# Clamp of the norms on ScalarE as relu and bias, negated maxima left in PSUM, rope and squares reading query and key units from two alternating PSUM banks

**Trace summary.** One profiled execution on the slowest core, in us unless ns is written; L12 is line 12 of the kernel. 1 busy time (PEld: TensorE's weight loads), 2 busy tenths in 40 slices (PEclk: granted clock), 3 DMA queues, 4 the chain that ended last, 5 costly groups with the idle time before them and its releaser, 6 DMA issues. The chain is left out here.

```text
span 5579.7 us, 143092 instructions
## 1 busy us (share of the span) xinstructions
PE 4987.9 (89%) x45920; PEld 3500.7 (63%) x45920; DVE 4869.3 (87%) x10385; ACT 3957.2 (71%) x12306; POOL 2751.3 (49%) x2605
## 2 busy tenths in 40 slices
PE   8999999978988888989888888889898898888897
PEld 5666666656666666666666666666666666666665
DVE  7888888879988898989889898989898898989897
ACT  3444444457777787878777777878787777878785
POOL 5555555545544444554444444445444454545443
PEclk9999999989999999999999999999999999999998
DMA  1000000001111111111111111111111111111111
GB/s 43 3 3 3 3 2 3 3 30 42 37 42 35 45 47 38 42 38 42 46 39 37 42 35 52 40 38 42 38 42 45 39 37 42 35 49 39 38 40 51
DMA packets 106210, 190.43 MB, mean 34 GB/s; under 512 B 20064, under 2 KB 26976, under 8 KB 105056
## 3 DMA queue, kind: packets, MB, share of 16 engines
q1 hardware_dynamic: 105440, 180.50, 11.9%
HBM read 25.23 MB, written 4.19 MB: 5 GB/s over the span
## 5 line engine op out<-in xcount | busy, mean ns | idle before, releaser
L1026 ACT ACTIVATE pr<-SB,nms,inv 128x96 f32<-128x96 f32 x3072 | 1281.0, 426 | 172.6 <-DVE nms L1173 82.5
L734 POOL TENSOR_TENSOR pr<-pr,rs 128x384 f32<-128x384 f32 x768 | 634.8, 827 | 1544.7 <-DVE rs L1182 1544.7
L718 POOL TENSOR_TENSOR rot<-rot,t 128x512 f32<-128x512 f32 x768 | 996.8, 1298 | 7.7 <-DVE t L1134 7.7
L780 PE MATMUL Q<-whi,xs_hi 128*128 (+1 forms) x1152 | 630.4, 547 | 242.0 <-issue 99.8
L1132 DVE TENSOR_TENSOR rot<-raw,tab 128x512 f32<-128x512 f32 x768 | 675.1, 879 | 118.6 <-ACT raw L990 118.6
L723 POOL TENSOR_TENSOR rot<-rot,inv 128x512 f32<-128x512 f32 x384 | 400.5, 1043 | 644.6 <-ACT inv L1002 644.6
L1026 ACT ACTIVATION_READ_ACCUMULATOR pr<-SB,nms,inv 128x1 f32 x3072 | 610.6, 199 | 0.0
L990 ACT COPY raw<-Q 128x512 f32<-128x512 f32 x768 | 453.3, 590 | 176.2 <-PE Q L782 175.6
L1134 DVE TENSOR_TENSOR t<-raw,tab 128x512 f32<-128x512 f32 x768 | 563.6, 734 | 0.0
L824 PE MATMUL OB<-prT,v 96*64 96x64 f32 x12288 | 548.4, 234 | 0.6 <-ACT prT L1042 0.6
L796 PE MATMUL TB<-ident,rot 128*128 128x128 f32 x3072 | 542.3, 303 | 3.3 <-POOL rot L723 3.3
(11 more groups left out here) (139 smaller groups left out, 11321.8 us busy)
## 6 DMA issues: line engine op xcount, KB each, us to landing
v<-vt SPq DMA_DIRECT2D x384, 192.0 KB, 2.6
v<-vt SPq DMA_DIRECT2D x384, 128.0 KB, 2.4
v<-vt SPq DMA_DIRECT2D x288, 64.0 KB, 2.0
stage<-in_next SPq DMA_DIRECT2D x47, 224.0 KB, 2.6
v<-vz SPq DMA_DIRECT2D x96, 64.0 KB, 1.9
fw<-in_fw SPq DMA_DIRECT2D x6, 537.0 KB, 3.7
wo<-in_wo SPq DMA_DIRECT2D x6, 512.0 KB, 4.8
x_scratch<-x1s SPq DMA_DIRECT2D x8, 256.0 KB, 2.0
```

What stands on the lines that cost most here:

```text
L718: pool.tensor_tensor(rot[:, c, :], rot[:, c, :], t2[:, c % 2, :], ALU.add).then_inc(S["rot0"], 1)
L734: pool.tensor_tensor(pr[:, k % 2, :, :], pr[:, k % 2, :, :], rs[:, k % 2, :].unsqueeze(2).to_broadcast([P, 4, KEYS]), ALU.mult).then_inc(S ...
L780: pe.matmul(dst, hi, whi[:, cols], start=True, stop=False)
L1026: nc.scalar.activation(pr[:, k % 2, unit, :], SH[:, h, j * KEYS:(j + 1) * KEYS], ACT.Exp, bias=nms[:, k % 2, unit:unit + 1], scale=inv[:, ...
```

**Timings so far.**

| what | value |
|---|---|
| time, median of 3 runs | 5570.17 us |
| profiled execution, its own time | 5581.45 us |
| profiled execution, span | 5579.7 us |
| TensorE matmul (PE) busy | 4987.9 us, 89% |
| VectorE (DVE) busy | 4869.3 us, 87% |
| ScalarE (ACT) busy | 3957.2 us, 71% |
| GpSimd (POOL) busy | 2751.3 us, 49% |
| granted TensorE clock, mean | 0.953 |

**Reference program.**

```python
# x is 8 x 512 x 128, float32
x = x + layernorm(talking_heads_attention(layernorm(x)))   # first stage, 16 heads of 8
y = layernorm(x)
for i in range(6):                                         # second stage, 16 heads of 64, window 32
    y = attn_layer(shift_tokens(y), Wqkv[i], q_scale[i], k_scale[i], Wo[i]) + y
    y = ffn_layer(shift_tokens(y), ln_g[i], ln_b[i], W1[i], b1[i], W2[i], b2[i]) + y
x = x + layernorm(y)

def attn_layer(x, Wqkv, qs, ks, Wo):
    q, k, v = split_heads(x @ Wqkv)
    q = q / maximum(norm(q, per head), 1e-12) * qs
    k = k / maximum(norm(k, per head), 1e-12) * ks
    q = q * cos * scale + rotate_half(q) * sin * scale      # tables by position
    k = k * cos / scale + rotate_half(k) * sin / scale
    sim = where(mask, -max_float, 8 * q @ k.T)              # each 32 queries see 64 keys
    return merge_heads(softmax(sim) @ v) @ Wo

def ffn_layer(x, g, b, W1, b1, W2, b2):
    a, gate = split((layernorm(x) * g + b) @ W1 + b1)
    return (a * gelu(gate)) @ W2 + b2
```

**Modification.** The bank for a query or key unit alternates: Q0 for even `c`, Q1 for odd `c`, where the values also go. The copy to `raw` is gone; ScalarE squares the unit from its bank, and VectorE forms the rope products from the bank, after the square. The sums of squares `ss` are no longer clamped by a maximum on VectorE: ScalarE computes relu(ss - 1e-24) and the logarithm adds the floor back as its bias. The negated maxima of the scores are written to two free columns of each score bank and read from there. The waits follow: a projection waits for the rope products of the unit two before it, on odd `c` also for the value copy, and the projection of values waits for the rope products of the unit before. The value copy no longer comes ahead of a square. The changed memsets, counts of a start semaphore, names and the start-up calls are cut from the diff.

```diff
@@ -604,11 +605,11 @@
             xs1 = [sb(f"xs1_{n}", [P, WINDOW + SEQ + 1], bctx, F32R)
                    for n in ("hi", "lo")]
             stage = sb("stage", [P, NEXT], bctx)
-            raw = sb("raw", [P, 2, 512], bctx)
-            sq = sb("sq", [P, 512], bctx)
+            sq = sb("sq", [P, 2, 512], bctx)
             ss = sb("ss", [P, 4, 8], bctx)
             ssc = sb("ssc", [P, 4, 8], bctx)
-            least = sb("least", [P, 8], bctx)
+            low = sb("low", [P, 1], bctx)
+            low_scaled = sb("low_scaled", [P, 1], bctx)
             lg = sb("lg", [P, 4, 8], bctx)
             inv = sb("inv", [P, 2, 4, 8], bctx)
             t2 = sb("t2", [P, 2, 512], bctx)
...
@@ -748,11 +748,12 @@
 
                 pool.memset(kT[:, :, 0:WINDOW], 0.0).then_inc(S["ones"], 1)
                 pool.memset(vz[:, :], 0.0).then_inc(S["ones"], 1)
-                pool.memset(least[:, :], 1.0e-24).then_inc(S["ones"], 1)
+                pool.memset(low[:, :], -NORM_FLOOR).then_inc(S["ones"], 1)
+                pool.memset(low_scaled[:, :], NORM_SCALE * NORM_FLOOR).then_inc(S["ones"], 1)
                 pool.memset(gel[:, 2, :], 0.0).then_inc(S["u0"], 1)
                 pool.wait_ge(S["u0"], 1)
                 pool.memset(gel[BIAS_ROW:BIAS_ROW + 1, 2, :], 1.0).then_inc(S["ones"], 1)
-                pool.wait_ge(S["ones"], 6)
+                pool.wait_ge(S["ones"], 7)
                 copy_in(0, -32)
                 copy_in(1, -16)
                 for c in range(3):
...
@@ -785,7 +786,7 @@
 
                     half, isk = divmod(c, 2)
                     lo = isk * INNER + half * 512
-                    exact_product(Q0[:, :], xsT, WINDOW + t * P, P, parity, lo).then_inc(S["qk"], 1)
+                    exact_product((Q0, Q1)[c % 2][:, :], xsT, WINDOW + t * P, P, parity, lo).then_inc(S["qk"], 1)
 
                 def project_v(t, half, parity, xsT):
                     exact_product(Q1[:, :], xsT, WINDOW + t * P, P, parity, 2 * INNER + half * 512).then_inc(S["vm"], 1)
...
@@ -850,7 +851,9 @@
                                 pe.wait_ge(S["split"], base + 16)
                             parity = (layer_of(it + 1) if t == 3 else layer_of(it)) % 2
                             xsT, tt = (xs0, 0) if t == 3 else (xs1, t + 1)
-                            pe.wait_ge(S["raw"], n)
+                            at_least(pe, S["rope"], n - 1)
+                            if c % 2:
+                                pe.wait_ge(S["vev"], 8 * it + 3 + k // 2)
                             project(n, tt, c, parity, xsT)
                         if not tail:
                             at_least(pe, S["exp"], 4 * (base + k))
...
@@ -860,7 +863,7 @@
                             pe.wait_ge(S["tev"], n - 2)
                             transpose_unit(n - 2, (k + 2) % 4)
                         if front and c % 2 == 0:
-                            pe.wait_ge(S["vev"], 8 * it + 2 + k // 2)
+                            pe.wait_ge(S["rope"], n)
                             project_v(tt, c // 2, parity, xsT)
                         if k % 4 == 2 and not (first and t == 0) and not (tail and t > 0):
 
...
@@ -984,11 +987,6 @@
                     for part in range(2):
                         nc.scalar.copy(xs1[part][:, :], xs0[part][:, :]).then_inc(S["xs1"], 8)
 
-                def raw_copy(n, c):
-                    act.wait_ge(S["qk"], n + 1)
-                    at_least(act, S["rope"], n - 1)
-                    nc.scalar.copy(raw[:, c % 2, :], Q0[:, :]).then_inc(S["raw"], 1)
-
                 def value_copy(it, t, half):
                     act.wait_ge(S["vm"], 8 * it + 2 * t + half + 1)
                     at_least(act, S[f"vd{half}"], 48 * (4 * it + t))
...
@@ -997,15 +995,19 @@
                 def rsqrt(n, t, c):
 
                     act.wait_ge(S["ss"], n + 1)
-                    nc.scalar.activation(lg[:, c, :], ssc[:, c, :], ACT.Ln, scale=NORM_SCALE).then_inc(S["lg"], 1)
+                    nc.scalar.activation(ssc[:, c, :], ss[:, c, :], ACT.Relu, bias=low[:, :],
+                                         scale=1.0).then_inc(S["over"], 1)
+                    act.wait_ge(S["over"], n + 1)
+                    nc.scalar.activation(lg[:, c, :], ssc[:, c, :], ACT.Ln, bias=low_scaled[:, :],
+                                         scale=NORM_SCALE).then_inc(S["lg"], 1)
                     act.wait_ge(S["lg"], n + 1)
                     nc.scalar.activation(inv[:, t % 2, c, :], lg[:, c, :], ACT.Exp, bias=log_scale[:, :],
                                          scale=-0.5).then_inc(S["rsq"], 1)
 
                 def square(n, c):
-                    at_least(act, S["ss0"], n)
-                    act.wait_ge(S["raw"], n + 1)
-                    nc.scalar.activation(sq[:, :], raw[:, c % 2, :], ACT.Square).then_inc(S["sq"], 1)
+                    act.wait_ge(S["qk"], n + 1)
+                    at_least(act, S["ss"], n - 1)
+                    nc.scalar.activation(sq[:, c % 2, :], (Q0, Q1)[c % 2][:, :], ACT.Square).then_inc(S["sq"], 1)
 
                 def body(it, first=False, last=False, tail=False):
                     base = STEPS * it
...
@@ -1014,7 +1016,7 @@
                         n = base + 4 + k
                         front = not tail and not (last and t == 3)
                         if front:
-                            raw_copy(n, c)
+                            square(n, c)
                         if not tail and not (last and k > 12):
                             rsqrt(n - 1, (k + 3) // 4, (k + 3) % 4)
                         if not tail:
...
@@ -1032,10 +1034,8 @@
                         if k == 4 and not first:
 
                             layernorm_rstd(nc, mv, eps, log_var, rstd, ln_f[1], ln_f[2], ln_f[3], base - 16, 16)
-                        if front:
-                            if c % 2 == 0:
-                                value_copy(it, t + 1, c // 2)
-                            square(n, c)
+                        if front and c % 2 == 0:
+                            value_copy(it, t + 1, c // 2)
                         if not (first and k == 0) and not (tail and k > 0):
                             act.wait_ge(S["pt"], base + k)
                             at_least(act, S["av"], base + k - 2)
...
@@ -1121,10 +1120,11 @@
                 def rope(n, t, c, layer):
 
                     kind = 2 * (c % 2)
-                    dve.wait_ge(S["raw"], n + 1)
+                    dve.wait_ge(S["sq"], n + 1)
                     at_least(dve, S["rot0"], n - 1)
-                    heads = raw[:, c % 2, :].rearrange("p (h e) -> p h e", e=HD)
-                    halves = raw[:, c % 2, :].rearrange("p (h w e) -> p h w e", w=2, e=HD // 2)[:, :, ::-1, :]
+                    unit = (Q0, Q1)[c % 2]
+                    heads = unit[:, :].rearrange("p (h e) -> p h e", e=HD)
+                    halves = unit[:, :].rearrange("p (h w e) -> p h w e", w=2, e=HD // 2)[:, :, ::-1, :]
                     at = 4 * TILES * (layer % 2) + TILES * kind + t
                     cos = tab[:, bass.ds(at, 1), :]
                     sin = tab[:, bass.ds(at + TILES, 1), :]
...
@@ -1137,10 +1137,8 @@
 
                 def norms(n, c):
                     dve.wait_ge(S["sq"], n + 1)
-                    dve.tensor_reduce(ss[:, c, :], sq[:, :].rearrange("p (h e) -> p h e", e=HD), AX_X,
-                                      ALU.add).then_inc(S["ss0"], 1)
-                    dve.wait_ge(S["ss0"], n + 1)
-                    dve.tensor_tensor(ssc[:, c, :], ss[:, c, :], least[:, :], ALU.max).then_inc(S["ss"], 1)
+                    dve.tensor_reduce(ss[:, c, :], sq[:, c % 2, :].rearrange("p (h e) -> p h e", e=HD), AX_X,
+                                      ALU.add).then_inc(S["ss"], 1)
 
                 def unit_copy(n, t, c):
                     half, isk = divmod(c, 2)
...
@@ -1163,7 +1161,7 @@
                         if not tail:
                             dve.wait_ge(S["sim"], base + k + 1)
                             at_least(dve, S["exp"], 4 * (base + k - 1))
-                            dve.tensor_reduce(nm[:, k % 2, :].rearrange("p (h j) -> p h j", h=2),
+                            dve.tensor_reduce(SH[:, :, 2 * KEYS:2 * KEYS + 2],
                                               SH[:, :, 0:2 * KEYS].rearrange("p h (j n) -> p h j n", n=KEYS),
                                               AX_X, ALU.max, negate=True).then_inc(S["max"], 1)
                             dve.wait_ge(S["max"], base + k + 1)
...
@@ -1171,7 +1169,7 @@
                             at = 4 * (c % 2)
                             q_inv = inv[:, t % 2, 2 * (c // 2), at:at + 4].rearrange("p (j h) -> p h j", h=2)
                             dve.tensor_tensor(nms[:, k % 2, :].rearrange("p (h j) -> p h j", h=2),
-                                              nm[:, k % 2, :].rearrange("p (h j) -> p h j", h=2), q_inv,
+                                              SH[:, :, 2 * KEYS:2 * KEYS + 2], q_inv,
```

(23 more changed lines are left out.)

**Forecast.** VectorE was taken to bound the second stage before, TensorE after the change. TensorE's 474 us of idle time less 170 us for the value-copy wait left a 304 us gain: 5265 us, range 5120 to 5430 us.

**Outcome.** New time over old: 0.992, so faster.

The kernel with the change takes 5531.94 us (median of 4 runs, 5526.47 to 5538.45), the kernel before 5573.89 us in the same comparison (4 runs). The ratio is 0.992, with a 95% interval of 0.9908 to 0.9932: faster, by 42 us. The profiled execution of the changed kernel took 5533.68 us, its granted clock was 0.946 (0.953 before).

A forecast was written before the change was run, and what follows sets the result against it.

The forecast's parts named there:

- its 474 us of idle time: Second stage: TensorE, busy 3826 of 4300 us, becomes the limit; its 474 us idle are the most to gain.
- VectorE sets the pace before: Second stage: VectorE is busy 3860 of 4300 us, in order with few gaps, about 5.64 us per step.
- the change takes about 541 us off it, all on the path: VectorE, second stage: loses 429 us of clamps and 112 us of first rope product, all on the present path.
- the first rope product falls from 879 to the 733 ns of the second: VectorE's first rope product: perhaps takes the second's time, as both read the same unit, an assumption; saves 112 us.
- the maxima in PSUM count as nothing: Negated maxima of the scores, kept in PSUM: counted as no change in time.
- the serial piece of value copy and product: Every second step, the next unit's product waits for the value copy behind four exponentials: 170 us likely, 229 at worst.
- ScalarE only gets freer: ScalarE: loses a copy of 589 ns and gets one small relu, so it gets freer; no cost counted.
- The slower outcome that was named, 5716 us: Copy and product, 1.79 us, exposed whole in 384 odd steps: 687 us against 541 saved; chance of slower 0.07.

**Why the prediction was wrong.**

The main cause first: the banks put the query and key units of every second step in the bank of the values, so their product waits for the value copy on ScalarE. That took 186 of the 230 us that the change gains without it. Keeping the units out of the values' bank, with all else as in the change, took the kernel to 0.9586 of the time before (5353.49 us, against 5583.56 us for the kernel before in that comparison), where the change itself reached 0.992. Moving the copy two exponentials earlier took it to 0.967 (5399.53 us). The changed kernel's TensorE waited 332 us for the copy between 1200 and 5400 us.

The prediction had priced that wait, at 170 us. What it had wrong is what it took the price from: it held that TensorE would give up all of its 474 us of idle time but for this wait. Without the shared bank the kernel gained 230 us and not 474 us. That shortfall is 244 us, less what a new wait for the rope products costs in that kernel, and the whole miss, from 5265 to 5532, is 267 us.

- **That VectorE sets the pace before, and that the change takes about 541 us off it, all on the path: right in the amount, wrong in the path.** It lost 559 us in the 4300 us read, although these hold 768 steps after the change and 762 before. But the clamp and the maxima alone, which take away a clamp of 429 us, gave 5459.70 us, only 124 us less than the kernel before in the same comparison.
- **That the first rope product falls from 879 to the 733 ns of the second, for no known reason: too little, and the trace has the reason.** Both now take 681 to 682 ns. Before, of the 768 first products, the 336 that began while an instruction of GpSimd had more than 0.15 us to run took 1133 ns in the mean, and the other 432 took 681 ns. The clamp of eight columns shows it more clearly still: 153 with no such instruction of GpSimd under way took 167 ns, and the other 615 took 658 ns in the mean, each 20 to 30 ns longer than what was left of the instruction of GpSimd. These are the first product and the clamp by line before, then the first product after (ns, minimum, median, maximum):

```profile
L1132 DVE TENSOR_TENSOR rot<-raw,tab x768: 673/691/1244, 1204.1 to 5512.0; 128x512 f32<-128x512 f32 x192
...
L1143 DVE TENSOR_TENSOR ssc<-ss,least x768: 166/572/1229, 1208.6 to 5515.1; 128x8 f32<-128x8 f32 x192
```

```profile
L1132 DVE TENSOR_TENSOR rot<-Q,tab x768: 680/681/692, 1199.0 to 5463.7; 128x512 f32<-128x512 f32 x192
```

  With the unit in PSUM the spread is gone: 306 of these products began under an instruction of GpSimd and took 681 ns as well. This agrees with the Trainium skill, "SBUF — State Buffer", section "SBUF: two separate sides": a VectorE instruction with two inputs in SBUF takes a port pair that it shares with GpSimd, and the one that comes second is blocked. With the copy kept and the clamp gone, the first product's mean rose to 967 ns.
- **That the maxima in PSUM count as nothing: about right.** The reduction went from 547 to 561 ns, the small product after it from 226 to 162 ns.
- **That TensorE would become the limit and give up its 474 us of idle time: this step failed.** With the change it kept 484 us of the 4300. What had been a wait of the scores for the exponentials (175 us) became a wait of the product for the value copy (332 us). With the units kept apart from the values TensorE still kept 341 us in 704 steps in which it had 430 us before, and the gain was 230 us. The idle time was not what VectorE's pace left over in every step: 303 of those 430 us lie in three of sixteen steps, with the layernorm, the Gelu and the end of the feed-forward part, and 238 us stayed there. The steps around the Gelu and the end of the feed-forward part take 8.9 and 8.8 us with the units kept apart, longer than before (8.4 and 8.1 us). Nor is TensorE's busy time fixed: in those 704 steps the same matmuls took 3541 us before, at a granted clock of 0.95, and 3431 us with the units kept apart, at 0.97. The prediction had not looked at single steps.
- **That the serial piece of value copy and product costs 170 us, at worst 229 us: the mechanism and the amount were near, the amount by luck.** In the runs, keeping values and units apart brought 186 us, net of a new wait for the rope products, so the piece by itself may cost more. The prediction spread a third of 1.79 us evenly over 384 steps, with the copy behind four exponentials in each. In the changed kernel 306 of the 341 us of the wait fall in two steps per sequence, where the layernorm, and the Gelu with its two table loads, stand ahead of the copy as well; all other steps together have 35 us.
- **That ScalarE only gets freer, so the relu is free: wrong by 59 us.** ScalarE's sum did fall, from 3383 to 3316 us of the 4300, but the square, relu, logarithm and exponential follow a product that is late, and stand before the next exponentials. Without any clamp the kernel took 5470.39 us, 0.9815 of the time before. The relu takes 296 ns, and the logarithm takes 301 ns with its bias from a tile and 205 ns without. The Trainium skill, "ScalarE: Activation LUTs", section "What ACT_TABLE_LOAD costs", states about 93 ns for each such operand; the 96 ns here agree.
- **The slower outcome that was named, 5716 us, did not come**: the wait for the copy reached 332 us and not 687 us.

The two parts of the change don't add up: the clamp and maxima alone gained 124 us, the banks alone with the clamp on VectorE 41 us, both together 42 us. With the shared bank, taking the clamp off VectorE is worth 64 us when nothing takes its place, and the relu costs 59 us of them. More than half of what VectorE gains turns into waiting: its idle time ahead of the maxima rose from 130 to 443 us between 1200 and 5400 us.

The clock is part of it. TensorE's mean granted clock was 0.946 with the change and 0.970 with the units kept apart from the values. In one place read it stood at 1.00 after TensorE had been idle for 0.12 us and at 0.50 after 3.54 us, where the second and third matmul of the product took 0.63 us each and not 0.39 and 0.40. Over the same 704 steps the changed kernel takes 163 us longer than the one with the units apart: 91 us of that is idle time and 72 us is busy time of the same matmuls. Whether the 72 us are all clock is not shown.

**What to carry to other kernels.**

When a buffer gets a second user, look up where its release stands in the order of the engine that frees it, and in every step, not only in the common one: here a bank shared with one copy took back 186 of 230 us, nearly all of the wait came in two of sixteen steps, and moving that copy brought 139 us without one instruction more. Work out the gain step by step, from the chain that comes next, and not as a share of the idle time of the next busiest engine: most of that idle time stood in three of sixteen steps, and stayed there. A small instruction on an engine with idle time still costs what it adds to a chain that waits for something late.

**What the runs showed of the hardware that was not expected.**

- The first rope product, 128 x 512 with both inputs in SBUF, took 681 ns in the mean without an instruction of GpSimd under way and 1133 ns with one (673 to 1244 ns in all); with one input in PSUM it took 680 to 692 ns in either case.
- Eight columns on VectorE, both inputs in SBUF, took 166 to 1229 ns (median 572 ns) for the clamp before. The cost was not in its size: it was 167 ns alone, and the rest was the remaining time of the instruction of GpSimd.
- An engine's wait can be filled by what stands ahead of it: putting the square behind the inverse norms, the same work in another order, cost 5662 - 5532 = 130 us.
